# A one-layer vision transformer on one core: attention closed on TensorE, squares from the unscaled product, expert queues rearranged, the convolution cut by batch half

## The chip, the core and the metric

The kernel runs on one core of one Trainium2 chip. Its engines run side by side and wait for one another by semaphores: PE (TensorE, matmuls and transposes into PSUM), DVE (VectorE), ACT (ScalarE), POOL (GpSimd, no access to PSUM) and SP (SyncE, which here only issues DMAs). The metric is device microseconds of one execution; the median of three runs of the kernel before is 142.26 us (142.11 to 142.68).

## The reference, cut to what matters

The input is 16 images of 96 x 96 x 3; 36 tokens and a class token per image give 592 tokens of width 128, kept with channels on the partitions and tokens along the free axis.

```python
# tokens: shifted images, 16x16 convolution, layer norm, dense
y = conv(concat([x, right, left, down, up]), conv_w) + conv_b
y = layernorm(y, 1e-3) * gamma + beta
h = concat([cls_tok, y @ dense_w + dense_b])            # 592 x 128
# attention on LN(h); spike(x) = floor(clip(x, 0, 4) + 0.5)
qkv = batchnorm(spike(layernorm(h)) @ Wqkv.T)           # moments over all tokens
q, k, v = spike(qkv)                                    # 8 heads of 16
o = spike((spike(q @ k.T) @ v) * 16 ** -0.5)
h = h + o @ Wproj.T + bproj
# 8 experts, top 2 by router, on f = LN(h)
h = h + f + sum_e gate_e * layernorm(f + relu(f @ w1[e] + b1[e]) @ w2[e] + b2[e])
```

## The kernel before, in words

Every engine has its own hand-written program, and each runs its instructions strictly in the order written; only semaphores tie them together. Seven stages follow one another.

1. **Convolution** (to 27.8 us). Pixels are turned by PE into `XT`; for eight slices `k` of the 3 x 256 + halo rows PE multiplies `wkc` by `XT`, once over 512 columns and once over the last 64 (`PCUTS`), columns ordered by patch column and band.
2. **Dense and two norms** (to 41.1). `squares(n, bank)` sums squares over the channels, one 128 x 1 matmul per tile of 128 tokens; `factor(n, bank)` on DVE turns the sum into an inverse root; three diagonal tiles `diag` come from DVE and two from ACT (`last_diagonals`); `spread(n, bank)` on PE broadcasts the factors over the partitions. This runs for the convolution's norm (n = 1), then, on the scaled product, for the norm before the attention (n = 2), then for the norm before the experts (n = 3). In between, weights of the attention are split into three bf16 parts (`bf16_part` on ACT, `remainder` on POOL, one subtraction on DVE).
3. **QKV and batch norm** (to 49.5): `stats`, `moments`, `norm_step`, then `clip` and `round` into bf16.
4. **Scores and weighted values** (to 57.9). Score tiles are capped from PSUM into `A` by DVE; V is turned by PE and copied into `vtok` by ACT; PE forms the products of both heads of a pair on all 32 rows, and DVE with ACT (`weighted_even`) picks the right half of the rows by a mask, scales, adds a tie, then clips and rounds into `os`.
5. **Projection, norm, router** (to 67.2).
6. **Experts** (to 129.3). For each expert `first(e, f)` and `second(e, f)` run on PE in four pieces f, as three products of high and low fp32r parts; `high` (ACT) and `low` (DVE) empty the bank between them. The parts are prepared during earlier stages and earlier experts: `first_row_off` (POOL; subtract the first row of w1, held in `head`), `high_first` (ACT), `low_first` (POOL or DVE), `means` (ACT, four pieces), `centre_second`, `high_second`, `low_second`. `bias_rows` on SP writes row 0 of the w1 parts by DMA; `first(e, 0)` waits for it (`s_row[e]`). `turn_back(e)` transposes the finished sum, `sums` and `finish` make its norm, `weigh` scales it and POOL's `add` collects it in `acc`.
7. **Closing** (to 140.2): the last expert's norm, the router-weighted offsets, and three DMAs out.

POOL's order for the expert weights is written by hand: experts 2 and 3 have `first_row_off` and `low_first` before the norm of stage 5, the others in a loop `for k in range(E - 1)`. On SP both late `head` loads wait for four `first_row_off` (`w1_sub` 4), and `bias_rows(0, 4)` goes out once for four experts. `stay_awake(n, bank)` are idle matmuls on PE whose result nobody reads.

## Time and profile before

| | |
|---|---|
| median of the runs | 142.26 us |
| the profiled execution, whole | 142.04 us |
| its span, first to last instruction | 140.2 us |
| busy: PE, weight loads, DVE, ACT, POOL | 123.5, 111.2, 100.9, 80.3, 64.3 us |
| chain that ended last: PE, DVE, ACT, issue | 64%, 23%, 8%, 3% |
| mean granted clock of TensorE | 0.988 |

A busy share is an average over stages with different limits. The chain of waits tells, for each moment, which engine the end was waiting for; a timeline of one engine tells how long an instruction took, how long the engine sat idle before it, and who released it. Times are us from the start of the span. L1328 is line 1328 of the kernel.

### The profile page before, as it was taken

The numbers are of one execution on the slowest core, as the hardware profiler recorded it, in microseconds if no ns is written. First come the engines' busy times: TensorE is split into PE (matmuls) and PEld (weight loads), VectorE is DVE, ScalarE is ACT, GpSimd is POOL, SyncE is SP. The second block draws the span as 40 slices with busy tenths as digits, with TensorE's granted clock in tenths as the row PEclk, the third lists the DMA queues.
The fourth block names the chain that finished last, engine by engine and source line by source line (L and its number), as shares of the span: only waits on it lengthen the run. The fifth ranks groups of instructions, "written<-read, shape, count | busy, mean of one in ns | idle before, by whom it ended". The sixth has DMA issues, their size and how long they took to land.

```text
span 140.2 us, 2892 instructions
## 1 busy us (share of the span) xinstructions
PE 123.5 (88%) x1009; PEld 111.2 (79%) x1009; DVE 100.9 (72%) x281; ACT 80.3 (57%) x262; POOL 64.3 (46%) x68
## 2 busy tenths in 40 slices
PE   4999998999899988777999969998899999999900
PEld 4999785679879967666989959997898999989800
DVE  5057793237699998988984634968789696967983
ACT  0434354078794859788636566676474858384500
POOL 8957503105212038204447893098492816063540
PEclk9999999999999999999999999999999999999995
DMA  5999926999991001700000000000000000000003
GB/s 133 250 302 251 276 75 205 143 350 299 277 323 61 0 5 49 224 36 0 0 5 0 2 4 1 5 2 0 1 0 1 5 0 0 0 0 5 2 0 89
DMA packets 10685, 11.85 MB, mean 85 GB/s; under 512 B 1239, under 2 KB 8286, under 8 KB 10478
## 3 DMA queue, kind: packets, MB, share of 16 engines
q1 hardware_dynamic: 9922, 11.18, 29.2%
q10 hardware_dynamic: 396, 0.36, 1.1%
q0 software_dynamic: 352, 0.12, 0.4%
q8 instruction: 8, 0.13, 0.4%
q14 instruction: 7, 0.06, 0.1%
HBM read 11.32 MB, written 0.30 MB: 83 GB/s over the span
## 4 chain that ended last, share of the span: by engine, by line
PE 64%; DVE 23%; ACT 8%; issue 3%; DVEq 0%; POOL 0%; ACTq 0%
PE PS L721 17%; PE PS L742 17%; PE PS L508 11%; PE PS L560 6%; PE PS L753 3%; PE PS L588 3%; DVE hs L1328 2%; PE PS L578 2%; ACT XT L819 2%; PE PS L599 2%; DVE f_s L1358 1%; DVE f_s L1360 1%; ACT hs L968 1%; PE PS L525 1%; DVE bnst L1157 1%
## 5 line engine op out<-in xcount | busy, mean ns | idle before, releaser
L721 PE MATMUL PS<-X3p,parts 128*128 128x296 f32 x192 | 31.8, 307 | 2.5 <-DVE hs L1328 1.4
L1328 DVE SCALAR_TENSOR_TENSOR hs<-PS,hs 128x592 fp32r<-128x592 f32 x32 | 24.7, 772 | 12.6 <-ACT hs L968 12.5
L968 ACT ACTIVATE hs<-PS 128x592 fp32r<-128x592 f32 x32 | 21.3, 666 | 21.6 <-PE PS L742 18.9
L742 PE MATMUL PS<-hs,parts 128*128 128x296 f32 x192 | 31.9, 303 | 0.1
L721 PEld LDWEIGHTS PS<-X3p,parts 128*128 128x128 f32 x192 | 27.2, 188 | 5.0 <-DVE hs L1328 3.2
L742 PEld LDWEIGHTS PS<-hs,parts 128*128 128x128 f32 x192 | 27.5, 189 | 0.7 <-issue 0.5
L508 PE MATMUL PS<-cst 128*128 128x128 f32 x164 | 20.5, 278 | 0.4 <-DVE A L1252 0.4
L508 PEld LDWEIGHTS PS<-cst 128*128 128x128 f32 x164 | 19.1, 192 | 0.8 <-DVE A L1252 0.5
L436 POOL TENSOR_TENSOR acc<-acc,sq 128x640 f32<-128x640 f32 x6 | 9.3, 1558 | 19.4 <-DVE sq L1380 19.4
L441 POOL TENSOR_TENSOR raw<-raw,head 128x512 f32<-128x512 f32 x8 | 10.2, 1276 | 14.3 <-DVE kvs L1214 8.5
L431 POOL TENSOR_TENSOR parts<-cen,parts 128x512 fp32r<-128x512 f32 x7 | 9.0, 1291 | 8.8 <-PE PS L588 7.4
L973 ACT ACTIVATE junk<-PS 128x128 bf16<-128x128 f32 x35 | 9.2, 286 | 2.0 <-PE PS L753 2.0
L560 PE MATMUL PS<-XT,wkc 128*128 128x512 f32 (+3 forms) x32 | 9.5, 436 | 0.4 <-ACT XT L819 0.4
L508 PE MATMUL PS<-twos 128*128 128x128 f32 x48 | 8.1, 351 | 1.8 <-DVE twos L1044 1.8
L839 ACT ACTIVATE spare<-raw 128x128 bf16<-128x128 f32 x32 | 9.4, 296 | 0.2
L508 PEld LDWEIGHTS PS<-twos 128*128 128x128 f32 x48 | 7.9, 264 | 1.8 <-DVE twos L1044 1.8
L1348 DVE SCALAR_TENSOR_TENSOR ysum<-PS,vecC,X 128x296 f32<-128x296 f32 x16 | 7.6, 519 | 2.3 <-PE PS L742 2.3
L560 PEld LDWEIGHTS PS<-XT,wkc 128*128 128x128 f32 (+1 forms) x32 | 5.2, 190 | 4.6 <-issue 4.5
L1380 DVE SCALAR_TENSOR_TENSOR sq<-PS,frw,gbc 128x128 f32<-128x128 f32 x30 | 8.3, 343 | 0.0
L445 POOL TENSOR_TENSOR parts<-raw,parts 128x512 fp32r<-128x512 f32 x6 | 7.6, 1280 | 0.6 <-ACT parts L846 0.6
L973 ACT ACTIVATION_READ_ACCUMULATOR junk<-PS 128x1 f32 x35 | 7.7, 219 | 0.0
L425 POOL TENSOR_TENSOR cen<-raw,w2m 128x512 f32<-128x512 f32 x6 | 6.3, 1043 | 2.3 <-DVE W L1390 2.3
(193 smaller groups left out, 203.8 us busy)
## 6 DMA issues: line engine op xcount, KB each, us to landing
raw<-in_L_ffn_w_dram SPq DMA_DIRECT2D x8, 512.0 KB, 8.7
head<-in_L_ffn_w_dram SPq DMA_DIRECT2D x4, 512.0 KB, 7.1
xin<-in_x_dram SPq DMA_DIRECT2D x2, 864.0 KB, 8.7
wsh<-in_L_tok_conv_w_dram SPq DMA_DIRECT2D x6, 192.0 KB, 9.6
wsh<-in_L_tok_conv_w_dram SPq DMA_DIRECT2D x4, 168.0 KB, 9.4
gbc<-in_L_ffn_gamma_dram SPq DMA_DIRECT2D x1, 512.0 KB
out_dram<-acc SPq DMA_DIRECT2D x2, 128.0 KB, 1.9
wt<-in_L_attn_Wqkv_dram SPq DMA_DIRECT2D x1, 192.0 KB, 10.8
```

Of the source, the lines that this page charges most:

```text
L431: nc.gpsimd.tensor_tensor(parts[:, e, 3, :], cen[:, e % 2, :], parts[:, e, 2, :].bitcast(F32), ALU.subtract).then_inc(w2_low, 1)
L436: nc.gpsimd.tensor_tensor(acc[:, :, :], acc[:, :, :], last_g, ALU.add).then_inc(acc_ok, 1)
L441: nc.gpsimd.tensor_tensor(raw[:, 0, e, :], raw[:, 0, e, :], head[:, e % 4, :], ALU.subtract).then_inc(w1_sub, 1)
L508: nc.tensor.matmul(PS[:, bank, BANK - 128:BANK], w, w, start=True, stop=True)
L560: mm = nc.tensor.matmul(PS[:, 6 + n, 0:b - a], wkc[0:rows, k, :], XT[0:rows, k, a:b], start=(at == 0), stop=(at == 7))
L721: mm = nc.tensor.matmul(PS[:, first_bank(e, f) + n, 0:TOK // 2], w[i], X3p[:, j, HALVES[n]], start=(i + j == 0), stop=(j == 1))
L742: mm = nc.tensor.matmul(PS[:, 4 + n, 0:TOK // 2], w[i], hs[:, j, f, HALVES[n]], start=(f + i + j == 0), stop=(f == FT - 1 and j == 1))
L839: m = nc.scalar.activation(spare[:, f, :], raw[:, 1, e, 128 * f:128 * f + 128], ACT.Identity, scale=1.0 / D, accum_out=w2m[:, e, f:f + 1])
L968: nc.scalar.activation(in_halves(hs[:, 0, f, :]), halves(first_bank(e, f)), ACT.Relu).then_inc(hi_ok, 1)
L973: nc.scalar.activation(junk[:, t, :], tile5(bank, t), ACT.Square, accum_out=ssq[:, t:t + 1]).then_inc(ssq_ok, 1)
L1328: nc.vector.scalar_tensor_tensor(in_halves(hs[:, 1, f, :]), halves(first_bank(e, f)), 0.0, in_halves(hs[:, 0, f, :]).bitcast(F32), ALU.max ...
L1380: y = nc.vector.scalar_tensor_tensor(to[:, t, :], tile5(bank, t), frw[:, t:t + 1], gbc[:, e, :], ALU.mult, ALU.mult)
```

## The change

- **Convolution**: two products of 288 columns, one for each half of the batch, in place of 512 and 64; ACT writes its result straight into token order with a column for the class token.
- **Squares from the unscaled product**: the sum of squares for norm 2 is no longer taken from the scaled tokens. PE multiplies the unscaled `ysb` by the dense weights, ACT squares that (`ysum`), and DVE assembles the variance from the square, a cross term (`b_ps`), a constant (`ksq`, `kv`, `kk`) and the first factor (`n_q`, `n_t`, `n_s`, `n_m`). The batch of matmuls for it runs beside the first factor. The second half of the dense product runs later, between and behind the two `spread`s, and H is formed by one DVE product `h1` ahead of `stats`.
- **Weights of the attention**: parts and remainders are cut into QKV (`qkv_part`, `qkv_rest`) and projection (`proj_part`, `proj_rest`); all remainders are now on DVE.
- **Attention**: V is written twice into `vtok`, each time with the other head of a pair zeroed, already scaled; PE accumulates both heads (64 matmuls of 37 columns a round for 32 of 74). Mask, tie and addition on DVE and ACT go away: one addition with clip and one rounding per half remain. ACT takes two of the roundings of Q and K and copies the late score tiles out of PSUM (`late_s`).
- **Expert queues**: DVE's `low_first(0)`, `low_first(1)` move to POOL, one `centre_second` moves ahead of the weighted values, the other behind the second residual, `low_second` changes places between DVE and POOL. POOL's `first_row_off(3)`, `low_first(2)`, `low_first(3)` move behind the router's gates; waits for `ffac` are put ahead of some POOL steps; ACT's means of experts 6 and 7 and its cast of experts 2 and 3 move into the experts. SP waits for two, then four, `first_row_off`, with one `head` load behind each, and sends bias rows for two experts, then one by one.
- **Closing**: `acc` is added by DVE before the last factor instead of by POOL beside it; `turn_back(E - 2)` goes ahead of `second(E - 1, 0)`.

```diff
--- the convolution (PE)
-                for n, (a, b) in enumerate(PCUTS):
-                    mm = nc.tensor.matmul(PS[:, 6 + n, 0:b - a], wkc[0:rows, k, :], XT[0:rows, k, a:b],
+                for n in range(2):
+                    mm = nc.tensor.matmul(PS[:, 6 + n, 0:PTOK // 2].rearrange("p (j m) -> p j m", j=SIDE), wkc[0:rows, k, :],
+                          XT[0:rows, k, :].rearrange("p (j h m) -> p j h m", j=SIDE, h=2)[:, :, n, :],
                                           start=(at == 0), stop=(at == 7))
--- SP
-            sp.wait_ge(w1_sub, 4)
-            pair_head(4)
-            pair_head(6)
             sp.wait_ge(b1_high, 1)
             sp.wait_ge(b1_low, 1)
-            bias_rows(0, 4)
-            for e in range(4, E):
+            sp.wait_ge(w1_sub, 2)
+            pair_head(4)
+            bias_rows(0, 2)
+            sp.wait_ge(w1_sub, 4)
+            pair_head(6)
+            for e in range(2, E):
                 bias_rows(e, e + 1)
--- POOL
-            remainder(0)
             first_row_off(0)
+            first_row_off(1)
+            pool.wait_ge(diag_ok, 6)
+            low_first(0)
             pool.wait_ge(qkv_ps, 1)
-            first_row_off(1)
-            pool.wait_ge(spike_ok, 7)
+            low_first(1)
+            pool.wait_ge(os_ok, 2)
+            low_second(0)
+            pool.wait_ge(bc_ps, 3)
             first_row_off(2)
-            first_row_off(3)
-            pool.wait_ge(av_ps, 1)
-            low_first(2)
-            low_first(3)
-            pool.wait_ge(bc_ps, 3)
-            low_second(1)
...
             pool.wait_ge(gate_ok, 1)
+            low_first(2)
             pool.wait_ge(w2_low, 2)
             centre_second(2)
+            first_row_off(3)
+            low_second(2)
+            low_first(3)
+            centre_second(3)
             first_row_off(4)
+            first_row_off(5)
+            low_second(3)
+            low_first(4)
+            low_first(5)
+            centre_second(4)
+            first_row_off(6)
+            low_second(4)
             pool.wait_ge(acc_ok, 2)
+            add(0)
+            centre_second(5)
+            first_row_off(7)
+            pool.wait_ge(ffac, 2)
+            low_first(6)
...
+            pool.wait_ge(ffac, E - 1)
             add(E - 3)
-            for tiles in (slice(0, 3), slice(3, TILES)):
-                nc.gpsimd.tensor_tensor(acc[:, tiles, :], acc[:, tiles, :], diag[:, tiles, :], ALU.add).then_inc(acc_ok, 1)
--- PE
+            dense(1, 0)
+            pe.wait_ge(c0_ok, 1)
+            nc.tensor.matmul(PS[:, 4, 202:203], centre, c0[:, 0:1], start=True, stop=True).then_inc(small_ps, 1)
+            pe.wait_ge(y_ok, 2)
+            dense(1, 1)
             squares(1, 5)
+            nc.tensor.matmul(PS[:, 1, 0:2], twos[:, :], ksq[:, :], start=True, stop=True).then_inc(k_ps, 1)
...
+            spread(1, 4)
+            dense(0, 0)
+            spread(2, 2)
+            dense(0, 1)
+            stay_awake(3, 7)
...
-                        for hp in range(4):
-                                vtok[rows, pr, 32 * hp:32 * hp + 32], A[rows, hp, pr, :], start=True, stop=True)
+                        for odd in range(2):
+                            for hp in range(4):
+                                at = PAIRS * D * odd + D * pr + 32 * hp
+                                                      vtok[rows, at:at + 32], A[rows, hp, pr, NT * odd:NT * odd + NT],
+                                                      start=(odd == 0), stop=(odd == 1))
-            stay_awake(8, 4)
--- ACT
                 if e + 1 < E:
                     high(e + 1, 0)
+                    if e == 1:
+                        act.wait_ge(wT_ps, 1)
+                        nc.scalar.copy(wT[:, :], wide(6, PAD)[0:E, :]).then_inc(wT_sb, 1)
...
                     high(e + 1, 2)
-                    elif e == 1:
-                        act.wait_ge(wT_ps, 1)
-                        nc.scalar.copy(wT[:, :], wide(6, PAD)[0:E, :]).then_inc(wT_sb, 1)
--- DVE
+            def qkv_rest(part):
+                dve.wait_ge(wpart_ok, part + 1)
+                src = wrem[:, part - 1, 0:3, :] if part else wtT[:, 0:3, :]
+                nc.vector.tensor_tensor(wrem[:, part, 0:3, :], src, wpart[:, part, 0:3, :], ALU.subtract).then_inc(wrem_ok, 1)
...
+            nc.vector.tensor_tensor(ksq[:, 0:1], c0[:, 1:2], c0[:, 1:2], ALU.mult).then_inc(ksq_ok, 1)
+            qkv_rest(0)
+            inverse(1, 5)
...
+            diagonals(1)
+            own.then(nc.vector.scalar_tensor_tensor(n_t[:, :], PS[:, 7, 0:TILES], 4.0 / D, r1[:, :], ALU.mult, ALU.mult))
+            own.then(nc.vector.tensor_tensor(n_s[:, :], n_t[:, :], kk[:, :], ALU.add))
+            proj_rest(0)
+            own.then(nc.vector.tensor_tensor(n_m[:, :], PS[:, 6, 0:TILES], n_q[:, :], ALU.mult))
+            nc.vector.tensor_tensor(r_of(2)[1][:, :], n_m[:, :], n_s[:, :], ALU.add).then_inc(v_ok, 1)
+            inverse(2)
+            diagonals(2)
...
+            qkv_rest(1)
...
-            low_first(0)
+            nc.vector.tensor_tensor(h1[:, :], X3[:, 0:TOK], h0[:, 0, 0:TOK], ALU.mult).then_inc(h0_ok, 1)
...
-            low_first(1)
...
+            centre_second(0)
             for rnd in range(2):
                 dve.wait_ge(av_ps, rnd + 1)
+                own.then(nc.vector.tensor_scalar(spk[:, HALVES[rnd]].rearrange("p (r h n) -> p h r n", h=2, n=NT),
+                                                 PS[:, 2 * rnd:2 * rnd + 2, 0:4 * NT].rearrange("p h (r n) -> p h r n", n=NT),
+                                                 TIE, CAP, ALU.add, ALU.min))
+                nc.vector.tensor_scalar(os_[:, HALVES[rnd]], spk[:, HALVES[rnd]], RNE, RNE, ALU.add,
+                                        ALU.subtract).then_inc(os_ok, 1)
-            centre_second(0)
-            centre_second(1)
...
-            low_second(0)
+            centre_second(1)
             factor(3, 0)
...
             low(0, 2)
+            low_second(1)
...
+            finish_power(E - 2)
             close_sum(E - 1)
-            finish_power(E - 2)
             own.mark(weigh(E - 2, 0, diag))
+            own.mark(nc.vector.tensor_tensor(diag[:, :, :], diag[:, :, :], acc[:, :, :], ALU.add))
```

## Rows read from the trace of the kernel before

**Rows 1.** Windows: stretch, length, busy us of PE, PEld, DVE, ACT, POOL, clock, DMA.
```profile
65.80:129.30 63.50, 60.38 (x423) 57.11 (x424) 47.19 (x120) 39.57 (x128) 35.08 (x31) 1.00 0.01 2
129.30:140.20 10.90, 3.85 (x28) 2.98 (x26) 8.02 (x19) 1.89 (x12) 4.07 (x4) 0.84 0.10 29
```
**Rows 2.** Chain of waits, norms to scores: start, length, engine, tile, line.
```profile
36.38 0.18 DVE r_v L1108
41.16 0.60 DVE parts L1090
46.30 0.14 DVE parts L1090
```
**Rows 3.** Timeline of POOL: start, length, line, operation [idle before, releaser].
```profile
34.63 1.28 POOL L441 TENSOR_TENSOR raw<-raw,head 128x512 f32<-128x512 f32 x1
...
72.03 1.04 POOL L425 TENSOR_TENSOR cen<-raw,w2m 128x512 f32<-128x512 f32 x1 [2.32 <-DVE W L1390]
...
96.32 1.28 POOL L445 TENSOR_TENSOR parts<-raw,parts 128x512 fp32r<-128x512 f32 x1
...
130.16 1.53 POOL L436 TENSOR_TENSOR acc<-acc,sq 128x640 f32<-128x640 f32 x1
```
**Rows 4.** Timeline of DVE, an expert's factor and the closing.
```profile
96.42 1.21 DVE L1360 TENSOR_TENSOR f_s<-f_s 128x5 f32<-128x5 f32 x1
...
130.23 1.50 DVE L1371 TENSOR_TENSOR frw<-f_s,W 128x5 f32<-128x5 f32 x1
...
133.25 0.82 DVE L1416 TENSOR_TENSOR diag<-PS,diag 128x640 f32<-128x640 f32 x1
...
134.27 0.89 DVE L1358 TENSOR_TENSOR f_s<-f_s 128x5 f32<-128x5 f32 x1
135.20 0.65 DVE L1360 TENSOR_TENSOR f_s<-f_s 128x5 f32<-128x5 f32 x1
```
**Rows 5.** Tile `head`, first load: duration, start, and us to landing.
```profile
L333 SPq DMA_DIRECT2D head<-in_L_ffn_w_dram x1: 467/467/467, 21.6 to 21.6; - x1
...
DMA to landing us min/median/max: 7.5/7.5/7.5
```
**Rows 6.** Chain of waits, scores to the norm of stage 5.
```profile
49.17 0.33 DVE qe L1221
...
51.14 1.09 PE PS L508 x8
...
52.84 1.07 ACT vtok L927 x2
...
57.92 1.20 DVE cen L1095 x2
...
61.65 0.18 ACT r_s L870
```
**Rows 7.** Timeline of PE, attention and experts.
```profile
53.81 0.33 PE L675 MATMUL PS<-A,vtok 37*32 37x74 bf16 x32
...
57.75 1.68 PE L685 MATMUL PS<-os,wpart 128*128 128x296 bf16 x12 [0.72 <-DVE os L1280]
...
76.24 2.06 PE L721 MATMUL PS<-X3p,parts 128*128 128x296 f32 x12
...
84.31 0.77 PE L753 MATMUL PS<-cst,ysum 128*128 128x128 f32 x5 [1.38 <-ACT h L1015]
...
98.79 1.08 PE L721 MATMUL PS<-X3p,parts 128*128 128x296 f32 x6 [1.23 <-DVE hs L1328]
```
**Rows 8.** Tile `head`, both late loads, then `b_row`, rows of single experts.
```profile
L333 SPq DMA_DIRECT2D head<-in_L_ffn_w_dram x2: 368/420/471, 54.0 to 54.5; - x2
...
DMA to landing us min/median/max: 6.0/6.4/6.8
...
L340 SPq DMA_DIRECT2D parts<-b_row x4: 497/575/591, 80.0 to 85.8; - x4
...
DMA to landing us min/median/max: 1.6/1.7/2.2
```

More of the change, by code:

```diff
@@ L79, in constants @@
     c[:, C_NHALF] = -0.5
+    for t in range(TILES):
+        c[:, C_CLS + t] = (128 * t + p) % NT == 0
+    c[:, C_NRNE] = -RNE
+    c[:, C_NRNE_ODD] = -RNE * c[:, C_ODD]
     return c
@@ L236, in vit_layer @@
         s_head = [sem(f"s_head_{e // 2}") for e in range(0, E, 2)]
-        s_row = [sem("s_row_early")] * 4 + [sem(f"s_row_{e}") for e in range(4, E)]
+        s_row = [sem("s_row_early")] * 2 + [sem(f"s_row_{e}") for e in range(2, E)]
         w1_sub = sem("w1_sub")
@@ L281, in gather, with tokens_of, columns_of @@
             return copy(own_px[:, k, :, :].rearrange("p j (r w) -> p j r w", w=PATCH), pix[:, :, :, :, c])
-        def by_column(row):
-            return row.rearrange("p (q j) -> p j q", j=SIDE)
+        def tokens_of(row, half):
+            return row[:, HALVES[half]].rearrange("p (b n) -> p b n", n=NT)[:, :, 1:NT].rearrange("p b (i j) -> p b i j", j=SIDE)
+        def columns_of(bank, half):
+            return PS[:, bank + half, 0:PTOK // 2].rearrange("p (j b i) -> p b i j", j=SIDE, i=SIDE)
+        k_first, k_rest = slice(0, K_FIRST), slice(K_FIRST, TOK)
+        q_first, q_rest = slice(0, 2 * EARLY * NT), slice(2 * EARLY * NT, TOK)
+        late = 2 * NT * (PAIRS - EARLY)
         block = ctx.enter_context(nc.Block())
@@ L468, in _ @@
             pool.wait_ge(gate_ok, 1)
+            low_first(2)
             pool.wait_ge(w2_low, 2)
             centre_second(2)
+            first_row_off(3)
+            low_second(2)
+            low_first(3)
+            centre_second(3)
             first_row_off(4)
-            pool.wait_ge(acc_ok, 2)
+            first_row_off(5)
[5 more added lines that the diff above has]
+            low_second(4)
+            pool.wait_ge(acc_ok, 2)
+            add(0)
[3 more added lines that the diff above has]
+            low_first(6)
+            low_second(5)
+            add(1)
+            centre_second(6)
+            pool.wait_ge(ffac, 3)
+            low_first(7)
+            low_second(6)
+            add(2)
+            centre_second(7)
+            pool.wait_ge(ffac, 4)
+            low_second(7)
+            add(3)
+            add(4)
             def inverse_root(e):
@@ L478, in inverse_root @@
                                         ALU.pow).then_inc(pow_f, 1)
-            for k in range(E - 1):
-                if k > 1:
-                    add(k - 2)
-                if k + 2 < E:
-                    low_second(k + 2)
-                if k + 3 < E:
-                    centre_second(k + 3)
-                if k + 5 < E:
-                    first_row_off(k + 5)
-                if k + 4 < E:
-                    low_first(k + 4)
             pool.wait_ge(s_gb, 32)
@@ L764, in _ @@
                     first(e + 1, 0)
+                if e + 1 == E:
+                    pe.wait_ge(lo_ok, E * FT - 1)
+                    turn_back(E - 2, 0)
                 second(e, 0)
@@ L861, in _ @@
[L861 to L866 removed]
+                act.wait_ge(conv_ps, half + 1)
@@ new lines, in _ @@
+                nc.scalar.activation(tokens_of(ysb, half), columns_of(6, half), ACT.Identity, bias=conv_bias).then_inc(y_ok, 1)
+            for half in range(2):
+                nc.scalar.activation(tokens_of(sq, half), columns_of(6, half), ACT.Square, bias=conv_bias).then_inc(sq_ok, 1)
+            act.wait_ge(wt_sb, 1)
+            qkv_part(0)
+            for half in range(2):
+                act.wait_ge(u_sb, half + 1)
+                nc.scalar.activation(ysum[:, HALVES[half]], h0[:, 1, HALVES[half]], ACT.Square).then_inc(sq_ok, 1)
@@ L886, in _ @@
[L886 to L892 removed]
+            nc.scalar.activation(wtT[:, 4, :], wtT[:, 3, :], ACT.Identity, bias=nmean8[:, 1:2]).then_inc(wcen_ok, 1)
+            proj_part(0)
+            high_first(0)
@@ L893, in _ @@
+            root(2)
+            proj_part(1)
+            means(0, (0, 1))
+            last_diagonals(2)
+            act.wait_ge(t_ps, 3)
+            nc.scalar.copy(h0[:, 0, HALVES[0]], PS[:, 0, 0:TOK // 2]).then_inc(t_sb, 1)
             for half in range(2):
@@ L953, in _ @@
             last_diagonals(3)
-            means(7)
+            means(4, (3,))
+            means(5)
             for half in range(2):
@@ L1044, in _ @@
                 nc.vector.memset(tile_, val).then_inc(tails, 1)
+            for tile_, val in ((ysb[:, :], 0.0), (h0[:, 1, TOK:PAD], 0.0)):
+                nc.vector.memset(tile_, val).then_inc(fills, 1)
+            nc.vector.memset(vtok[:, :], 0.0).then_inc(vt_zero, 1)
             def own_pixels(m):
@@ new lines, in diagonals, with proj_rest @@
+            def diagonals(n):
+                if n == 2:
+                    dve.wait_ge(bc_ps, 1)
+                for t in range(3):
+                    nc.vector.tensor_scalar(diag[:, t, :], ident, r_of(n)[5][:, t:t + 1], None, ALU.mult).then_inc(diag_ok, 1)
+            def factor(n, bank):
+                inverse(n, bank)
+                diagonals(n)
+            def proj_rest(part):
+                dve.wait_ge(wproj_ok, part + 1)
+                if part:
+                    dve.wait_ge(prem_ok, part)
+                src = wrem[:, part - 1, 3:5, :] if part else wtT[:, 3:5, :]
+                nc.vector.tensor_tensor(wrem[:, part, 3:5, :], src, wpart[:, part, 3:5, :], ALU.subtract).then_inc(prem_ok, 1)
```

396 lines of the change are left out of this document (199 added, 197 removed).

## The prediction

> **What bounds the kernel now.** I read the windows by stage first, then the chain of waits, then the timelines of the engines around each link of the chain. In the experts TensorE is busy 60.4 of 63.5 us at clock 1.00 [rows 1]: there only its few stalls can be won. The stages before and the closing are different: the chain runs through DVE with short hops to ACT and PE, and TensorE is kept running by idle matmuls. In the closing TensorE is busy 3.9 of 10.9 us [rows 1]. So the time between 28 and 67 us and after 129 us is a list of DVE instructions, and what stands in that list, and what holds one of them up, is what counts.
>
> One fact decides much below. A DVE product of 5 columns takes 0.18 us [rows 2]; one with both operands in SBUF took 1.21 us, from 96.42 to 97.63, while a POOL instruction ran from 96.32 to 97.60 [rows 3, 4]. It happened again at 130.23 (1.50 us) against POOL's 130.16 to 131.69 [rows 3, 4]. Such a DVE instruction ends when POOL's ends. I call this "held".
>
> All sums are made against the profiled execution, 142.04 us with 140.2 of span and 1.84 around it; the median is 0.2 us higher, which I neglect.
>
> **Front, to the batch norm: 0.4 us lost.** POOL no longer has `remainder` ahead of its first `first_row_off`, so it runs that as soon as `head` has landed, 21.6 + 7.5 = 29.1 us [rows 5], not at 34.63 [rows 3]: two instructions of 1.28 us, to 31.7. Just there DVE now has the square of the constant and `qkv_rest(0)`, both with two SBUF operands. The square is held to the end of the first, `qkv_rest(0)` to the end of the second; it then takes 0.5 us (384 columns, by 0.82 for 640 [rows 4]), to 32.2. This doesn't depend on when the convolution ends, so the gain of the equal halves (no weight loads behind 64 columns; between 0 and 1 us) is hidden; the two later convolution copies and the second half of the dense product lie beside it too. From 32.2 DVE has, to the variance of the second norm, 16 small instructions at about 0.2, one hop to ACT of 0.25 (0.18 for the root [rows 6]) and `proj_rest(0)` of 0.35: 3.8, so 36.0 against 36.56 before [rows 2]. Behind the diagonals the gain is lost: two products `h1` (0.8 by columns) run beside POOL's `low_first(0)`, which the same diagonals release; `qkv_rest(1)` is then held for some 0.45 and takes 0.5. DVE reaches the spikes about 0.3 later than before. `h1` over 592 columns (0.75) stands where `low_first(0)` stood (0.60 [rows 2]): together 0.4 later. From both sides: with nothing held the front is 1.2 earlier; with one more POOL instruction in the way 0.9 later still. I take the held case, since the landing is read and not guessed.
>
> **Batch norm to the norm of stage 5: 3.4 us won.** `low_first(1)` delayed the first clip by about 0.4: its tail stands on the chain at 46.30 and, like the first one's 0.60, it goes on to 46.8 [rows 2]. One rounding of Q (0.33 [rows 6]) goes to ACT, where it lies beside DVE's next ones. The scores start 0.8 earlier, the V chain 0.5. That much is partly given back, for `proj_rest(1)` and the first cap now stand ahead of V's rounding, which ends where it did. But TensorE's idle matmuls, which held V's transposes to 51.14 + 1.09 = 52.2 [rows 6], are three and not four and start 0.6 earlier: they end at 51.4, with V's rounding. `vtok` follows at 52.1, not 52.84 [rows 6]. The cost moved onto ACT, two late copies at the price of the `vtok` copies (1.07 for two [rows 6]) and 0.35 of `proj_part(2)`, ends at 52.0, just in time: its cover is 0.1 us and anything above delays V one for one. The weighted values need twice the matmuls, at half the columns: between 0.33 (columns alone) and 0.66 a round (each at the price of one before [rows 7]); I take 0.6, since these are too short for columns to count. Rounds end at 53.3 and 53.9. What DVE and ACT did behind them (eight masked products, two clips, two roundings) is now one clip of 0.45 (296 columns, by 0.82 for 640 [rows 4] and a little) and one rounding of 0.25 per half, the first half beside the second round. `centre_second(0)` (0.6 [rows 6]) moves ahead of them, beside the first round. `os` ends at 54.9 and not at 57.9 [rows 6]: 3.0 won. The two `centre_second` (1.20) on the chain before the residual [rows 6] go too, but then TensorE is late next: nine of the twelve projection matmuls (1.26 of 1.68 [rows 7]), idle ones and the squares lie end to end on it. From the end of the projection (57.75 + 1.68 = 59.4) to the root took 2.2 [rows 6, 7], with a short wait for the residual in it; so from `os` to the root now takes some 3.3 and not 3.7 [rows 6]. `centre_second(1)` before `factor(3, 0)` on DVE is covered by those squares with 0.1 to spare. Sum 3.4; between 2.4 (V copies with runs of 16 columns dearer by half on ACT) and 4.2 (matmuls of 37 columns at half price and no wait on PE).
>
> **Experts: 0.2 us lost.** Two stalls of TensorE go. ACT copies `wT` one piece earlier, so `turn_back(0)` no longer waits 1.38 us [rows 7]. POOL waits for `ffac` before its steps, so the factors of experts 1 on are not held; the 1.23 us at 98.79 [rows 7] go. But a wait takes their place. `low_second(1)` (0.6) now stands on DVE before the gates, so these come at 72.6, not 72.0 [rows 3]. POOL then does `low_first(2)`, `centre_second(2)`, `first_row_off(3)`: 1.28 + 1.04 + 1.28 [rows 3], to 76.2. Only then may SP issue the last `head` load (0.4) and, behind it in the same queue, expert 2's bias rows (0.55 each [rows 8]), to 77.8. TensorE wants them for `first(2, 0)`, the second half of the piece at 76.24 [rows 7], at 77.3, and everything on it queues behind. If the rows land 1.7 after issue as single ones do [rows 8], it waits to 78.9: 1.6 lost. Behind the 512 KB of the load: two loads landed in 6.8 [rows 8], so with 1.7 of latency each takes 2.55, and one is down 4.2 after 76.2, at 80.4: 3.1 lost. I take 2.5, nearer the loads' row as they share the queue. The Trainium skill (DMA: Bandwidth & Descriptors, "Two DMAs through the same engine are not ordered") says that descriptors start in order within one queue of one DMA engine; by that the loss is the 3.1 and the sum 0.6 us worse, while no row here separates the two. The bias rows of later experts, and POOL's list up to expert 7, come over 3 us before their use, by the same 1.3 per instruction. The new order puts POOL's work for experts 4 and 6 beside the factor of expert 0, where POOL was idle: held once, 0.3 (0 to 1.0). ACT's means for experts 6 and 7 are put one or two at a time between two `high`, where ACT idles (39.6 of 63.5 us busy [rows 1]); were that cover gone, each piece would delay one bank by its length. Sum: 1.38 + 1.23 - 2.5 - 0.3 = -0.2, between -1.5 and +1.0.
>
> **Closing: 1.7 us won.** The factor of expert 6 was held for 1.50 [rows 4] behind the last sum; POOL now waits for it, so it costs 0.18 and lies ahead of that sum: 1.4 won with `turn_back(E - 2)` earlier. The addition of `acc` moves onto DVE: 0.82 lost [rows 4]. POOL's two additions no longer hold the last factor: 0.89 + 0.65 against 0.36, 1.2 won [rows 4]. Sum 1.7; 1.0 if the power for expert 6 arrives after that sum.
>
> Total: -0.4 + 3.4 - 0.2 + 1.7 = 4.5, so 142.04 - 4.5 = **137.5 us**.
>
> **Rivals.** (1) The holds and the queue bite less: the front gains up to 1.2, expert 2's rows cost 1.6, attention gives 3.9; 142.0 - 1.2 - 3.9 - 1.0 - 1.7 = 134.2. For it: all depends on where POOL's instructions fall to some tenths. Against: the landing of `head`. (2) The attention gives only part: `vtok` copies late by 0.5 each, the gates' chain 3.1 with the first factor held 1.0: 142.0 + 0.4 - 2.4 + 1.5 - 1.7 = 139.8. This also covers the change not doing what it says there. (3) Slower than before: TensorE loses its clock. Idle matmuls are taken out before the projection and thinned before the scores, and the wait at expert 2 is about 2.5 us long. In the trace a stall of 1.38 us left the experts at clock 1.00 [rows 7, 1]; only the closing, with nothing on TensorE at its end, shows 0.84 [rows 1], a mean of full rate (2.4 GHz) and half (1.2). At half clock each us of matmul work costs one more; 4.5 us of it, most of an expert, eat the whole gain, and from there it is slower. Nine would give 142.0 - 4.5 + 9 = 146.5. The Trainium skill (TensorE: Matmul & The Clock Gate, "HAM oscillation") says that waits between bursts throw the array back to half rate, which speaks for this rival; the stalls in this trace didn't do so.
>
> **How the numbers follow.** Forecast 136 to 138.8: 0.48. Rival 1, 133.8 to 136: 0.25. Rival 2, 138.8 to 141.4: 0.20. Rival 3: 0.05; no change, 0.02. The range runs from rival 1's sum to rival 2's, 134.2 to 140.0. About 0.5% is what a measurement of this kernel can tell from no change; faster by more, under 141.5: 0.92, within: 0.03, slower: 0.05.
>
> **What would show it.** Front: the product with two SBUF operands (`qkv_rest(0)`) ending with POOL's second `first_row_off` near 31.7, and the first `stats` at 42.2 or so; at 40.7 rival 1 holds. Attention: `os` done 13.1 us after the first `stats`, not 16.2. Experts: one stall of TensorE of 1.6 to 3.1 us at expert 2 and none at `turn_back(0)`. Closing: from the last sum to the first of the last five DVE instructions 4.3 us, not 6.3. It would be wrong most of all if POOL's list falls behind TensorE in later experts, or if the granted clock drops in the experts.

## The result and the profile after

The changed kernel took 142.66 us (median of 20 runs, 139.82 to 144.72), the kernel before beside it 142.67 (20 runs, 141.86 to 145.47): no change, where 137.5, and 134.2 to 140.0, was forecast. Over the runs of each kernel that lie within 1.5% of its fastest (only six of the changed kernel's 20) the ratio is 0.987 [0.983, 0.9915]; since that spread turns out to be the kernel's own, the medians of all runs are what I explain. The profiled execution took 140.53 us, span 138.7.

The windows by stage first, as in [rows 1]: stretch, length, then busy us of PE, PEld, DVE, ACT and POOL, granted clock, DMA share and GB/s.

```profile
61.50:129.80 68.30, 61.45 (x424) 58.49 (x424) 47.37 (x121) 42.91 (x146) 39.90 (x35) 0.98 0.05 9
129.80:138.70 8.90, 3.73 (x27) 2.89 (x25) 6.14 (x20) 1.89 (x12) 1.55 (x1) 0.83 0.12 35
```

The first matmuls of the experts, before and after:

```profile
65.81 5.07 PE L721 MATMUL PS<-X3p,parts 128*128 128x296 f32 x30 [0.84 <-ACT X3p L957]
...
61.57 5.07 PE L764 MATMUL PS<-X3p,parts 128*128 128x296 f32 x30 [0.40 <-ACT X3p L1015]
```

The experts begin at 61.57, not 65.81: 4.2 won ahead of them. They last 68.3 and not 63.5 us: 4.8 given back. The closing lasts 8.9 and not 10.9: 2.0 won. Where the experts lost it stands in TensorE's timeline (start, length, line, operation, [idle before, releaser]), which answers [rows 7]:

```profile
77.60 1.71 PE L764 MATMUL PS<-X3p,parts 128*128 128x296 f32 x6 [4.30 <-DMA parts<-b_row]
...
84.69 0.71 PE L796 MATMUL PS<-cst,ysum 128*128 128x128 f32 x5
...
88.84 1.09 PE L764 MATMUL PS<-X3p,parts 128*128 128x296 f32 x6 [0.15 <-DVE hs L1429]
...
92.07 1.10 PE L764 MATMUL PS<-X3p,parts 128*128 128x296 f32 x6 [1.33 <-DVE hs L1429]
```

A wait of 4.30 us for expert 2's bias rows, and behind it six matmuls in 1.71 us that take 1.09 elsewhere; the wait at `turn_back(0)` is gone (84.69 has no idle time); a wait of 1.33 is there, with 0.15 in front of it, for the factor of expert 0. The queue of SyncE, then the chain of waits at that place:

```profile
71.97 0.37 SPq L350 DMA_DIRECT2D head<-in_L_ffn_w_dram  x1
72.45 3.18 SPq L357 DMA_DIRECT2D parts<-b_row  x4
```
```profile
73.06 4.41 DMA parts<-b_row
...
77.60 1.71 PE PS L764 x6
```

The rows were issued at 72.45 and 73.06, right behind the load of `head`, and TensorE wanted them at 73.3. The second took 4.41 us to land, where rows of single experts had taken 1.7 [rows 8]; even at 1.7 it would have come after 73.3. TensorE in windows (stretch, length, busy (matmuls), granted clock, DMA share, GB/s), around two places:

```profile
33.00:34.00 1.00, 0.51 (x4) 0.68 1.13 348
34.00:35.00 1.00, 1.00 (x6) 0.50 0.90 273
...
36.00:37.00 1.00, 1.00 (x5) 0.61 1.09 322
...
77.00:78.00 1.00, 0.40 (x2) 0.87 0.00 0
78.00:79.00 1.00, 1.00 (x6) 0.50 0.00 0
...
80.00:81.00 1.00, 1.00 (x6) 0.50 0.00 0
```

Twice the granted clock is at half (1.2 of 2.4 GHz): behind the 4.30 us wait, which costs some 1.5 us more, and from 33.4 us, behind some 4 us of one-column matmuls (`squares(1, 5)`, the products with `c0`, those with `ysum`: 29.30 to 33.29) with one gap of 0.20 us in them and one of 0.49 behind them. In the trace of before it fell only at the very end. VectorE and GpSimd, front and first factor:

```profile
29.89 0.73 DVE L1232 TENSOR_TENSOR ksq<-c 128x1 f32<-128x1 f32 x1
30.55 0.54 DVE L1218 TENSOR_TENSOR wrem<-wtT,wpart 128x384 f32<-128x384 f32 x1
...
31.66 0.58 DVE L1188 TENSOR_TENSOR r<-r,r 128x5 f32<-128x5 f32 x1
...
37.71 1.11 DVE L1218 TENSOR_TENSOR wrem<-wrem,wpart 128x384 f32<-128x384 f32 x1
...
41.07 1.21 DVE L1279 BATCH_NORM_STATS2 bnst<-PS 128x6 f32<-128x296 f32 x3
...
88.99 0.76 DVE L1460 TENSOR_TENSOR f_s<-f_s 128x5 f32<-128x5 f32 x1
...
90.21 1.13 DVE L1466 SCALAR_TENSOR_TENSOR frw<-f_s,W 128x5 f32<-128x5 f32 x1
```
```profile
29.34 2.88 POOL L453 TENSOR_TENSOR raw<-raw,head 128x512 f32<-128x512 f32 x2 [2.17 <-DMA head<-in_L_ffn_w_dram]
37.13 1.28 POOL L457 TENSOR_TENSOR parts<-raw,parts 128x512 fp32r<-128x512 f32 x1 [4.92 <-DVE diag L1198]
...
88.45 1.28 POOL L453 TENSOR_TENSOR raw<-raw,head 128x512 f32<-128x512 f32 x1
90.04 1.28 POOL L443 TENSOR_TENSOR parts<-cen,parts 128x512 fp32r<-128x512 f32 x1 [0.31 <-ACT parts L903]
```

### The profile page after: what moved, and what is told of

Its sections match the earlier page's. It is cut to its first block, busy times and chain, and to the rows that moved or that the text cites. A ratio compares the mean times of both kernels' runs of the same rounds, so it can differ in the third digit from the quotient of the medians.

```text
span 138.7 us, 2972 instructions
## 1 busy us (share of the span) xinstructions
PE 119.9 (86%) x1025; PEld 109.8 (79%) x1025; DVE 100.3 (72%) x288; ACT 82.1 (59%) x269; POOL 63.5 (46%) x67
## 4 chain that ended last, share of the span: by engine, by line
PE 43%; DVE 28%; ACT 11%; DMA 10%; issue 4%; POOL 2%; SPq 1%; DVEq 0%; ACTq 0%; POOLq 0%
PE PS L764 14%; PE PS L785 13%; DMA wsh<-in_L_tok_conv_w_dram 7%; PE PS L584 6%; DVE hs L1429 4%; DMA parts<-b_row 3%; PE PS L796 2%; ACT hs L1026 2%; ACT junk L1031 2%; PE PS L614 2%; ACT XT L862 2%; DVE ysum L1450 1%; ACT pre L974 1%; ACT spare L891 1%; DVE bnst L1279 1%
## 5 line engine op out<-in xcount | busy, mean ns | idle before, releaser
L764 PE MATMUL PS<-X3p,parts 128*128 128x296 f32 x192 | 32.4, 311 | 6.6 <-DMA parts<-b_row 4.3
L764 PEld LDWEIGHTS PS<-X3p,parts 128*128 128x128 f32 x192 | 27.8, 192 | 9.0 <-issue 5.1
L785 PEld LDWEIGHTS PS<-hs,parts 128*128 128x128 f32 x192 | 28.2, 193 | 0.3 <-issue 0.3
L457 POOL TENSOR_TENSOR parts<-raw,parts 128x512 fp32r<-128x512 f32 x8 | 10.3, 1286 | 15.0 <-DVE diag L1198 4.9
L532 PE MATMUL PS<-cst 128*128 128x128 f32 x104 | 13.5, 279 | 0.3 <-ACT pre L974 0.3
L532 PEld LDWEIGHTS PS<-cst 128*128 128x128 f32 x104 | 12.4, 192 | 0.8 <-ACT pre L974 0.5
L584 PE MATMUL PS<-XT,wkc 128*128 128x288 f32 (+1 forms) x32 | 8.9, 420 | 0.8 <-ACT XT L862 0.4
L532 PE MATMUL PS<-twos 128*128 128x128 f32 x48 | 7.6, 337 | 1.8 <-DVE twos L1121 1.8
L584 PEld LDWEIGHTS PS<-XT,wkc 128*128 128x128 f32 (+1 forms) x32 | 5.7, 189 | 2.8 <-issue 1.0
L290 ACT COPY own_px<-xin 96x768 f32<-96x768 f32 x2 | 2.5, 1272 | 6.6 <-DMA xin<-in_x_dram 6.6
## 6 DMA issues: line engine op xcount, KB each, us to landing
wt<-in_L_attn_Wqkv_dram SPq DMA_DIRECT2D x1, 192.0 KB, 10.9
```

Source lines behind the costliest of these rows:

```text
L457: nc.gpsimd.tensor_tensor(parts[:, e, 1, :], raw[:, 0, e, :], parts[:, e, 0, :].bitcast(F32), ALU.subtract).then_inc(w1_low, 1)
L532: nc.tensor.matmul(PS[:, bank, BANK - 128:BANK], w, w, start=True, stop=True)
L584: mm = nc.tensor.matmul(PS[:, 6 + n, 0:PTOK // 2].rearrange("p (j m) -> p j m", j=SIDE), wkc[0:rows, k, :], XT[0:rows, k, :].rearrange("p ...
L764: mm = nc.tensor.matmul(PS[:, first_bank(e, f) + n, 0:TOK // 2], w[i], X3p[:, j, HALVES[n]], start=(i + j == 0), stop=(j == 1))
L785: mm = nc.tensor.matmul(PS[:, 4 + n, 0:TOK // 2], w[i], hs[:, j, f, HALVES[n]], start=(f + i + j == 0), stop=(f == FT - 1 and j == 1))
```

## The experiments

Four theories were open. Q: the wait at expert 2 comes from the place of its rows behind `head` in SyncE's queue. C: the half clock behind the wait comes from the wait. H: what GpSimd holds on VectorE (first factor, front, closing) is on the chain. K: the half clock in the front comes behind the narrow matmuls, and is what sets the runs of this kernel apart. Times are medians; the kernel before ran beside each.

**a1: rows of expert 2 ahead of the load.**
```diff
+            bias_rows(2, 3)
             sp.wait_ge(w1_sub, 4)
             pair_head(6)
-            for e in range(2, E):
+            for e in range(3, E):
```


> The changed kernel, with one line moved on SP: expert 2's bias rows go out before SP waits for the fourth first_row_off and issues the last head load. Theory Q (TensorE's 4.30 us wait at expert 2 is SP's order: the rows are issued 2.3 us late, and then lie in the queue behind 512 KB of head): rows issued at about 69.8, landed by 72.1, before TensorE wants them at 73.1; the wait is gone, with it the stretch at half clock behind it (1.5 us): 140.5 - 4.3 - 1.5 = 134.7 us, less what the held factor of expert 0 then costs more or less (0 to 1). Rival P (POOL's list is late whatever SP does): the wait moves to the next thing that POOL owes, at least 2 us of it stay, time 137.5 or more. Rival C (the clock falls by itself, not because of the wait): 4.3 gained, half clock still seen in the experts: 136.2.

Measured 135.96 us (134.18 to 137.90), ratio 0.949 [0.939, 0.960], span 132.3. In TensorE's timeline the same six matmuls have no idle time ahead of them:

```profile
72.79 1.08 PE L765 MATMUL PS<-X3p,parts 128*128 128x296 f32 x6
...
85.76 1.09 PE L765 MATMUL PS<-X3p,parts 128*128 128x296 f32 x6 [1.31 <-DVE hs L1430]
```

Moving two small transfers ahead of one load and of the wait in front of it gave 6.4 us of span. Of it 4.3 is the wait, 1.5 the clock behind it (the granted clock stays at 1.00 through the experts), and 0.46 lies ahead of the experts, which begin at 61.11 here.

**a2: rows behind the wait for GpSimd, but still ahead of the load.**
```diff
             sp.wait_ge(w1_sub, 4)
+            bias_rows(2, 3)
             pair_head(6)
-            for e in range(2, E):
+            for e in range(3, E):
```


> The changed kernel, SP still waits for the fourth first_row_off, but then issues expert 2's bias rows first and the last head load behind them. Separates the two parts of the wait. Theory Q, queue part: the rows land 1.7 us after their own issue, at about 74.3, TensorE waits 1.2 us instead of 4.3, and its clock stays up: 140.5 - 3.1 - 1.5 = 135.9. Rival W (a DMA of a single row simply takes that long when POOL and the others are busy, the head load ahead of it doesn't matter): the rows land 4.5 us after issue as before, TensorE waits 3.8 us, 140 us.

Median 138.92 (135.91 to 139.24), between the two. The median can't decide it, since in the profiled run the clock was at half in the front and twice more (55.3 to 58.7 and 62.1 to 65.6). The chain of waits decides:

```profile
74.89 0.56 SPq L357
...
75.50 1.74 DMA parts<-b_row
...
77.37 1.06 PE PS L765 x6
```

Issued as late as in the changed kernel, the rows landed in 1.74 us and not 4.41, and TensorE waited 1.16 us and not 4.30. So 3.1 of the 4.3 is the place behind the load, 1.2 the wait for GpSimd. Q holds. Behind a wait of 1.16 us the clock stayed at 1.00.

**a3: TensorE kept running in the wait** (`stay_awake(16, 7)` ahead of `s_row[2]`, rows late as in the changed kernel).

> The changed kernel with 16 idle matmuls (32 instructions of 0.11 us, 3.6 us) on TensorE ahead of the wait for expert 2's rows; nothing else. They fill the wait and must not lengthen it. Theory C1 (the clock fell because TensorE stood still in the wait, and it cost 1.5 us behind it): wait unchanged in length to within 0.2, granted clock 1.00 from 72 to 83, 140.5 - 1.5 = 139.0. Rival C2 (the granted clock has no effect that this kernel feels there, the slow matmuls behind the wait are due to something else): 140.5, and the first 6 matmuls behind the wait still take 1.7 us and not 0.83.

```profile
76.66 3.84 PE L532 MATMUL PS<-cst 128*128 128x128 f32 x32
81.28 1.09 PE L766 MATMUL PS<-X3p,parts 128*128 128x296 f32 x6 [0.78 <-DMA parts<-b_row]
```

The wait is as long as before (76.6 to 81.3), but the six matmuls behind it take 1.09 and not 1.71, and the clock stays at 1.00 from 66 us to the closing. The fall behind the wait came from TensorE standing still in it: from the first of these matmuls to the next piece that reads `X3p` it is 2.2 us here and in a1, and 3.7 in the changed kernel, which is the 1.5. The median, 139.96 (138.62 to 142.60), ratio 0.978 [0.968, 0.988], lies between the two theories, again because in some runs the clock fell elsewhere: in the profiled one from 31.0 to 41.2 and from 61.7 to 65.1.

**a4: a1 with the closing as before** (last sum ahead of the last-but-one factor; `acc` added on GpSimd).

> As a1_rows_first, with the closing of the kernel before: POOL adds acc beside the last factor, the factor of expert 6 comes after the last sum and POOL does not wait for it. To be compared with a1_rows_first in the same call. Theory H (POOL's instruction holds DVE's products with both operands in SBUF; 1.7 us in the closing): 1.7 slower than a1, 136.4, with products of 5 columns of 0.6 to 1.5 us at the end. Rival N (the closing is bound by PE and ACT anyway): within 0.5 of a1.

Median 135.24 (135.03 to 136.89), no longer than a1 by the medians, whose runs spread over 3.7 us. By the traces it is: span 133.3 against 132.3, and from the end of the last sum to the first of the last five products 5.3 against 4.2 us. VectorE in a4:

```profile
124.31 0.77 DVE L1477 TENSOR_TENSOR frw<-f_s,W 128x5 f32<-128x5 f32 x1
...
127.63 0.89 DVE L1464 TENSOR_TENSOR f_s<-f_s 128x5 f32<-128x5 f32 x1
128.55 0.65 DVE L1466 TENSOR_TENSOR f_s<-f_s 128x5 f32<-128x5 f32 x1
```

The last factor is held as in [rows 4] (0.89 and 0.65 there), the factor of expert 6 only for 0.77 and not 1.50. The edit is worth 1.0 by these two traces, not 1.7; the medians don't show it.

**c3: the new closing alone, on the kernel before.**

> The kernel before with the new closing alone. Theory S, the prediction's term: 1.7 us off, span 138.5, from the last sum to the first of the last five 4.3 and not 6.3. Theory T (the closing wins only with the new order of GpSimd's queue, since in the old one the addition of expert 5 still lies beside it): 1.0 or less, as the reverse edit on the changed kernel showed 1.0 in its span.

142.07 against 142.53 us beside it, ratio 0.996 [0.993, 1.000]. VectorE:

```profile
131.50 0.17 DVE L1368 TENSOR_TENSOR frw<-f_s,W 128x5 f32<-128x5 f32 x1 [1.78 <-POOL f_s L477]
131.58 0.96 DVE L1345 SCALAR_TENSOR_TENSOR ysum<-PS,vecC,X 128x296 f32<-128x296 f32 x2
...
136.09 0.17 DVE L1357 TENSOR_TENSOR f_s<-f_s 128x5 f32<-128x5 f32 x1
...
136.72 1.39 DVE L1423 SCALAR_TENSOR_TENSOR acc<-PS,frw,diag 128x128 f32<-128x128 f32 x5
```

Every hold is gone and the last stretch is 4.2, but VectorE now waits 1.78 us for the power of expert 6 ahead of the last sum, where it waited 0.82 for TensorE before. The span is 140.3 as before, since in this run the clock fell from 63.1 to 66.5 and the experts began 1.25 later. From the end of TensorE's last sum to the end of the last five products it is 7.2 us, where it was 8.3 before: 1.1 won. T's number is right and its reason is not. GpSimd stood idle for 2.20 us ahead of that power and waited for ScalarE, and ScalarE had waited 1.10 us for `turn_back(E - 2)`; on TensorE that stands behind one more run of six matmuls than in the changed kernel. The prediction's "1.0 if the power arrives after that sum" is this case. a4 has it the other way round (`turn_back(E - 2)` early, the old order of VectorE) and also takes 7.2; with both, the changed kernel takes 6.4. So each is worth about 1 us, and they add.

**b1: the narrow matmuls of the front made wide** (rows late as in the changed kernel).
```diff
-  mm = nc.tensor.matmul(PS[:, bank, t:t + 1], sq[:, 128 * t:128 * t + 128], ones[:, :], ...
+  mm = nc.tensor.matmul(PS[:, bank, 100 * t:100 * t + 100], sq[:, 128 * t:128 * t + 128], ones[:, 0:100], ...
...
-  ... PS[:, 7, t:t + 1], h0[:, 1, 128 * t:128 * t + 128], c0[:, 1:2], ...
+  ... PS[:, 7, 100 * t:100 * t + 100], h0[:, 1, 128 * t:128 * t + 128], c0[:, 1:2].to_broadcast([128, 100]), ...
...
-  ... PS[:, 6, t:t + 1], ysum[:, 128 * t:128 * t + 128], ones[:, :], ...
+  ... PS[:, 6, 100 * t:100 * t + 100], ysum[:, 128 * t:128 * t + 128], ones[:, :], ...
```


> The changed kernel with the three runs of one-column matmuls in the front (squares of the first norm, the products with the class column, squares from the unscaled product) made 100 columns wide, all columns the same, and the first of each 100 read; the rows of expert 2 stay late. Theory K: the changed kernel's median (142.66) lies above its profiled run (140.53) because TensorE's granted clock falls behind these runs of narrow matmuls, for 3.3 us in its own profile and for 7 to 10 us in those of two later kernels. A 128-column matmul of the spread took 0.12 us at full clock, a one-column one 0.12 as well, so the wide ones cost at most 0.3 us in all and the clock stays at 1.00 from 28 to 42 us: median 140.9, mean granted clock 0.95 or more in most runs. Theory L: the fall has another cause (the waits, or the chip's state in that run): 0.50 is still seen between 31 and 42 us and the median stays at 142.5.

Measured 140.48 us (139.98 to 141.01, six runs), 143.38 for the kernel before beside it; ratio 0.983 [0.979, 0.988]. The front in one window, TensorE in the changed kernel:

```profile
28.00:42.00 14.00, 12.27 (x81) 0.88 0.98 312
```

and in b1:

```profile
28.00:42.00 14.00, 11.43 (x85) 1.00 0.98 304
```

Ten such matmuls took 1.25 to 1.34 us instead of 1.17 to 1.25, and the clock no longer falls there. The fastest run is no faster (139.98 against 139.82); what is gone are the long ones: the range is 1.0 us and not 4.9, in six runs against 20, and the mean granted clock of the runs is 0.954 to 0.977 where it was 0.907 to 0.965. The wait for expert 2's rows is still there (4.26).

What a fall in the front costs depends on how long it lasts. With 3.4 us at half clock (changed kernel, a1, a4, b3) the first `stats` came at 40.6 to 41.1, about as with wide matmuls (40.3 to 41.0). VectorE's own list is nearly as long there: its next diagonals start at 36.37 in the changed kernel and at 36.23 in b4, which keeps the full clock. With 6.8 us (a2) it came at 41.93, with 10.2 us (a3) here:

```profile
43.61 1.21 DVE L1281 BATCH_NORM_STATS2 bnst<-PS 128x6 f32<-128x296 f32 x3
```

So the short fall in the profiled run of the changed kernel is nearly free. Its long runs are those with a lower mean clock (144.72 us at 0.909, 139.82 at 0.965); where in them the clock fell is not traced.

**c4: the kernel before, its 20 idle matmuls in the front one column wide** (only in the three calls between the spreads).
```diff
-  nc.tensor.matmul(PS[:, bank, BANK - 128:BANK], w, w, start=True, stop=True)
+  nc.tensor.matmul(PS[:, bank, BANK - 1:BANK], w, ones[:, :], start=True, stop=True)
```


> The kernel before with its twenty idle matmuls between the spreads of the front made one column wide and otherwise left as they are. Theory K: the time of each stays (0.12 us), TensorE is as busy as before, but the granted clock now falls to 0.50 somewhere from 34 to 42 us, in the profile or in most of the runs: mean clock lower by 0.02 and the median 0.7 to 2 us above the runs of the kernel before beside it. Theory L: no change in clock or time.

146.24 us (145.25 to 148.66) against 142.53 (142.11 to 145.08): ratio 1.021 [1.015, 1.028], mean granted clock 0.91 to 0.95 against 0.94 to 0.99. TensorE's timeline, then its windows:

```profile
33.59 2.07 PE L510 MATMUL PS<-ones,cst 128*128 128x1 f32 x18
35.52 1.25 PE L583 MATMUL PS<-ones,sq 128*128 128x1 f32 x10
36.63 1.25 PE L510 MATMUL PS<-ones,cst 128*128 128x1 f32 x10
38.44 2.31 PE L593 MATMUL PS<-diag,twos 128*128 128x128 f32 x10 [0.55 <-DVE diag L1121]
```
```profile
28.00:42.00 14.00, 13.42 (x95) 0.88 1.02 299
42.00:70.00 28.00, 26.20 (x302) 0.80 0.19 58
```

As many matmuls in as much time (2.07 us for 18 records; 2.17 before), and the clock falls, from 38.7 to 48.9 in this run: the spread that took 1.38 at full clock takes 2.31. The loss, 3.7 us, is over the expected 0.7 to 2; the clock was also at half from 66.0 to 76.2, which I don't explain, so not all of the 3.7 is the front's. Over all traces of this case: in the front (28 to 42 us) the mean clock was 0.63 to 0.88 in all seven kernels with the narrow run, and 1.00 in all seven others. K holds, with one limit: the runs of the kernel before spread by 3.6 us too, with a full clock in its front, so the narrow matmuls are not the only thing that sets runs apart.

**b2: a1 with the wide matmuls of b1.**

> The same wide matmuls on the kernel that issues expert 2's bias rows ahead of the head load. Theory K: no half clock ahead of the closing in most runs, so a median of 134.3 against the 135.96 of the kernel with narrow ones, and a spread under 2 us where that one had 3.7. Theory L: a median of 135.9 and the same spread.

134.85 us (134.22 to 135.89), ratio 0.943 [0.938, 0.948]: a1's fastest run (134.18), without its long ones. In the profiled run the clock fell from 53.7 to 57 and from 60.6 to 64, so K is not the whole of it.

**b3: a1, and GpSimd waits for the factor of expert 0.**
```diff
+            pool.wait_ge(ffac, 1)
             first_row_off(6)
             low_second(4)
```


> Expert 2's rows issued first, and GpSimd waits for the factor of expert 0 before it subtracts expert 6's first row, so that no product of GpSimd lies beside that factor's two short products on VectorE. Theory H: the 0.82 and 1.07 us of these two products fall to 0.17 each, and TensorE's wait of 1.31 us behind them goes (0.1 or less is left): experts shorter by 1.3 us, span some 131.0 at the clock of the kernel without this wait (132.3). Theory N (another chain ends as late): the two products are short, but the wait shrinks by less than 0.5 us.

134.41 us (132.82 to 137.05), ratio 0.932 [0.926, 0.939], span 131.0 as expected. The two products of VectorE:

```profile
82.73 0.16 DVE L1462 TENSOR_TENSOR f_s<-f_s 128x5 f32<-128x5 f32 x1
...
83.35 0.17 DVE L1468 SCALAR_TENSOR_TENSOR frw<-f_s,W 128x5 f32<-128x5 f32 x1
```

0.16 and 0.17, where the changed kernel had 0.76 and 1.13, and no idle time of TensorE is left behind them. H holds here.

**b4: rows first, factor freed, wide matmuls (those of the norm of stage 5 too).**

> All three: rows first, factor freed, wide matmuls in the front and for the squares of the norm of stage 5. If the theories Q, H and K hold and their gains add, the median is 132.8 (142.66 less 4.3 and 1.5 for the rows and the clock behind their wait, 1.3 for the factor, 1.5 to 2 for the clock in front, with half of a us left for narrow matmuls elsewhere). If the clock falls all the same, 134.6.

133.04 us (132.19 to 134.62) against 143.38: ratio 0.929 [0.923, 0.934]. The median is near the 132.8 that was expected if the gains add. Step by step, from 142.66, they are 2.2 for the wide matmuls (b1), 5.6 for the rows (b1 to b2), 1.8 for the factor and the last wide ones (b2 to b4). They add only roughly: without the wide matmuls the rows gave 6.7 (a1, four runs), so rows and wide matmuls together gave 7.8 and not 8.9; the kernel before took 142.67 beside the first of these and 143.38 beside the others.

**c1: b4, two subtractions of GpSimd in the front cut to 8 of 512 columns.**

> The kernel with rows first, factor freed and wide matmuls; the subtraction of the first rows for experts 0 and 1 on GpSimd is cut to 8 of 512 columns (the other columns keep their first row, so the outputs of these two experts are not the reference's). Theory F, the prediction's step on the front: these two subtractions hold VectorE's products with two SBUF operands (square of the class constant 0.63, then a 5-column product 0.58, where free ones take 0.15 and 0.17), and all of it lies on the chain: the first batch statistics start 0.9 earlier than 40.92. Theory G (they are hidden behind TensorE's narrow matmuls or the diagonals): less than 0.3 earlier.

132.30 us (131.94 to 132.53). VectorE, against 29.99 0.63, 31.66 0.58 and a first `stats` at 40.92 in b4:

```profile
30.11 0.15 DVE L1237 TENSOR_TENSOR ksq<-c 128x1 f32<-128x1 f32 x1
...
31.48 0.17 DVE L1193 TENSOR_TENSOR r<-r,r 128x5 f32<-128x5 f32 x1
...
40.34 1.21 DVE L1284 BATCH_NORM_STATS2 bnst<-PS 128x6 f32<-128x296 f32 x3
```

The front is 0.58 shorter, 0.70 counted from the first of these products' inputs (`c0`, 0.12 later in this run). Neither theory's number: the holds are on the chain, but 0.2 of the 0.9 was hidden by TensorE's squares, for which VectorE waits between the two.

**c2: b4 with idle matmuls in TensorE's waits of the attention.**

> The kernel with rows first, factor freed and wide matmuls, and idle matmuls behind the early scores, behind the weighted values and between the two halves of the first projection, where TensorE waited 0.65, 0.49 and 0.19 us. If the half clock seen from 54 to 58 us (and in another kernel from 60 to 64) comes behind the gaps and short matmuls of the attention, it goes: median 132.4 instead of 133.04 and a spread of 1 us. If the fill takes more than it gives, 133.3.

133.16 us (132.60 to 133.55), ratio 0.932 [0.928, 0.937]. In the profiled run no half clock is left ahead of the closing, and the range is 1.0 and not 2.4 us, but the median did not come down. b4 and c2 are the best full kernels of the study, 7% under both.

## Why the prediction was wrong

A gain of 4.5 us was forecast; the medians say 0.0, the profiled executions 1.5.

**Front: -0.4 forecast, +0.6 measured** (first `stats` at 41.07; in the kernel before, by the same view, at 41.67).

```profile
41.67 1.22 DVE L1157 BATCH_NORM_STATS2 bnst<-PS 128x6 f32<-128x296 f32 x3
```

The mechanism was there, GpSimd's two subtractions from 29.34 on, 2.88 us long. But the second product, `qkv_rest(0)` (30.55, 0.54), was not held: it got in between the two, and GpSimd's pair took 2.88 instead of 2.56. What was held is a 5-column product later (31.66, 0.58). What failed here is the prediction's "`qkv_rest(0)` to the end of the second": it was done at 31.09 and not 32.2, and the first of the small instructions that were to follow it ran while GpSimd's second one was under way. So the variance of the second norm was ready at 35.0 and not 36.0. With the holds gone (c1) the front is 0.6 to 0.7 earlier still, 1.2 to 1.3 in all; the prediction had 1.2 for nothing held. `qkv_rest(1)` took 1.11 where 0.95 was forecast.

**Attention: 3.4 forecast, 3.6 measured** (from the first `stats` to the first expert matmul 20.5 us against 24.1). `os` was done at 54.25, 13.2 us after the first `stats` (forecast 13.1). The terms came out too, to some 0.2 us: a round of weighted values took 0.6 (0.6 taken), the clip 0.47 (0.45), the rounding 0.32 (0.25), and the root began 3.1 after `os` (3.3).

**Experts: -0.2 forecast, -4.8 measured.** This is the step that failed. Both waits that were to go went, 1.38 and 1.23. The wait in their place was sized at 2.5, between 1.6 and 3.1; it was 4.30. The order was right: `head`, and the rows behind it. The Trainium skill (DMA: Bandwidth & Descriptors, "Two DMAs through the same engine are not ordered") says that descriptors start in order within one queue of one DMA engine. Here the load had landed 5.1 us after its issue and the rows 0.4 later, which agrees. What failed is the size. Of the 1.8 us by which 2.5 fell short, 0.6 is the choice of a value below the 3.1 of the ordered case. The other 1.2 is that case itself: from two loads that landed in 6.8 us [rows 8] I took 2.55 for each and 1.7 of latency, 4.2 for one. One alone took 5.1, and the rows another 0.4. Halving a pair that ran side by side does not give the time of one. The held first factor was 1.33 and 0.15, not 0.3 (0 to 1.0): two products were held, not one, the second of them the fused one at 90.21, which the bound of 1.0 left out.

**The clock.** Rival 3 was priced for the case that it turns the sign (4.5 us), and dismissed since a stall of 1.38 left the clock at 1.00. The stall that came was three times as long, and a3 shows that 1.5 us of the loss hang on it. The rule that I named for this rival (the Trainium skill, TensorE: Matmul & The Clock Gate, "HAM oscillation": waits between bursts throw the array back to half rate) agrees with this fall. It is not what happened in the front: there TensorE had gaps of 0.20 and 0.49 us only, b1 kept the full clock with gaps of 0.41 and 0.93 us, and the clock fell behind one-column matmuls (b1, c4). The prediction looked at idle matmuls that were "taken out before the projection and thinned before the scores"; that most of the twenty idle ones between the norms, 128 columns wide, give way to one-column products there was not in it. This is what lifts the median 2.1 us over the profiled execution, where the kernel before has 0.6: with the wide matmuls of b1 the median is 140.48, as low as that profiled execution.

**Closing: 1.7 forecast, 2.0 measured**, by the mechanism told: the held factors gone, from the end of the last sum to the last five 4.2 us (forecast 4.3). c3 and a4 show that VectorE's order and `turn_back(E - 2)` earlier on TensorE are worth about 1 us each.

Against the forecast, then: front 1.0 better, attention 0.2, closing 0.3; the rows 1.8 worse, the clock behind them 1.5, the first factor 1.2. Together that is the 3.0 us by which the profiled execution missed 137.5, and without the front's gain, which came because a step of the prediction failed, it would have been 4.0; the clock in the front, which differs from run to run, makes up the rest to 142.66. (The upper end of the range, 140.0, was given as rival 2's sum, which is 139.8; 142.66 lies above either.)

Not settled: why the clock fell at 53 to 58 or 60 to 67 us in the profiles of a2, a3, b2, b4 and c3, and from 66 in c4 (c2 filled the gaps there and it did not, in one profile). One execution of each kernel is traced, so how often they occur is known only from the spread of the runs.

## What to carry to other kernels

Before a small transfer is put behind a large one in a queue, look at who waits for the small one: two rows of 2 KB behind a 512 KB load cost 3.1 us of a kernel with a span of 138.7, the wait ahead of the load another 1.2 and the half clock behind it 1.5, and one moved line gave all of it back. When matmuls that only kept the array running are replaced by useful ones, compare their widths too: the granted clock by windows has to be read after the change, and the spread of the runs with it. A short VectorE product with two SBUF operands must be placed against GpSimd's list, not only against its own engine's.

## What the runs showed of the hardware

- Behind or inside some 4 us of one-column matmuls, with gaps of 0.3 us at most in them, the granted clock fell to 0.50 for 3.4 to 10.2 us. With 100 or 128 columns in their place or between them, in about the same time each (ten in 1.17 to 1.25 us narrow, 1.25 to 1.38 wide), it did not (seven traces of each).
- Behind a wait of 4.3 us of TensorE the granted clock was at half for 3.4 us (changed kernel) and 6.8 us (b1). Behind a wait of 1.16 us (a2), and behind the long one when idle matmuls filled it up to its last 0.78 us (a3), it stayed at 1.00.
- A fused product (scalar, tensor, tensor) of 5 columns with both tensors in SBUF is held by GpSimd like a plain one: 1.13 us, 0.17 when free.
- A waiting VectorE product can get in between two GpSimd instructions that stand back to back (30.55, 0.54 us): being late for one does not mean waiting for both.
- A load of 512 KB alone landed in 5.1 us, and a single row behind it in its queue in 4.41, ahead of it in 1.74.
